# One row of cross and heads per chunk, the states of a batch together, and another prologue in a linear-attention tower

## The edit

On TensorE, `states` makes the states of all three chunk ends together, before the attention; VectorE masks and adds them up, and ScalarE and VectorE split them once a batch. Each chunk then has one row: cross of both halves, the four groups of `attend`, and after that the four `weights` of the next chunk, each followed by a piece of filling work. In the prologue, the load of the QKV weights no longer waits for the low-rank factors, the weights have a buffer apart from V, they are summed, centred and split by thirds of the columns, between steps of the low-rank product; dummy matmuls (`keep_warm`) are put between the steps, and VectorE instead of GpSimd zeroes two buffers. Of the rewritten functions only the lines after are shown.

```diff
-        raw_qkv = V[:, :, :].rearrange("p c n -> p (c n)")[:, 0:KD * QKV].rearrange("p (k n) -> p k n", k=KD)
+        raw_qkv = wts[:, :, :, :].rearrange("p a h t -> p (a h t)")[:, 0:KD * QKV]\
+            .rearrange("p (k n) -> p k n", k=KD)
...
+            nc.gpsimd.memset(warm[:, :], 1.0).then_inc(s_warm, 1)
...
-            for x in (k_group, q_group):
-                last = nc.gpsimd.memset(x[:, :, :].bitcast(F32), 0.0)
-            last.then_inc(s_gzero, 1)
...
+            def keep_warm(n):
+                for _ in range(n):
+                    mm(ps[:, 5, 0:D], warm[:, 0:P], warm[:, :], start=True, stop=True)
             def turn(dst, src):
...
+                for k in range(KD):
+                    last = mm(ps[:, j, 0:THIRD], ones, raw_qkv[:, k, j * THIRD:(j + 1) * THIRD],
+                              start=(k == 0), stop=(k == KD - 1))
                 last.then_inc(s_wsum, 1)
             def ff_sums():
...
                 if c > 0:
                     pe.wait_ge(s_atlo, done(b, 2 * C, 2 * c - 1 + half))
-                    if half == 0:
-                        pe.wait_ge(s_st, done(b, C - 1, c))
                     if (c, half) == (1, 0):
+                        pe.wait_ge(s_st, done(b, 1, 1))
                         pe.wait_ge(s_qgrp, done(b, 1, 1))
                     for i in range(2):
-                        last = mm(heads_ps[:, 4 * half + i:4 * half + 4:2, :], st[:, i * P:(i + 1) * P],
+                        last = mm(heads_ps[:, 4 * half + i:4 * half + 4:2, :], st[:, c - 1, i * P:(i + 1) * P],
                                   q_group[:, 2 * half:2 * half + 2, c * P:(c + 1) * P], start=(i == 0), stop=False)
                     if half == 1:
                         last.then_inc(s_cross, 1)
-                elif b.reg is not None or b.fixed > 0:
-                    pe.wait_ge(s_atlo, done(b + -1, 2 * C, 2 * C - 1 + half))
...
+            def states(b):
+                if b.fixed == 0:
+                    pe.wait_ge(s_vev, C + 2 * (C - 1))
+                else:
+                    pe.wait_ge(s_atlo, done(b + -1, 2 * C, 2 * C))
+                for c in range(C - 1):
+                    for g in range(G):
+                        last = mm(state_ps[32 * g:32 * (g + 1), c, :], k_rep[:, c, 32 * g:32 * (g + 1)],
+                                  V[:, c, g * HG * E:(g + 1) * HG * E], start=True, stop=True,
+                                  tile_position=(0, 32 * g))
                 last.then_inc(s_stmm, 1)
             def attend(b, c, g):
...
-            low_rank()
+            pe.wait_ge(s_warm, 1)
+            keep_warm(4)
             pe.wait_ge(s_cst, 16)
-            w_sums()
+            for stage, j in enumerate((2, 0, 1)):
+                low_rank(stage)
+                w_sums(j)
             b0 = Batch(0)
+            keep_warm(2)
             do_turn_a(b0)
+            keep_warm(2)
             pe.wait_ge(s_lbs, 1)
             for pair in range(2):
                 do_lora(b0, pair)
+            keep_warm(2)
             do_turn_y(0, b0, 0)
-            pe.wait_ge(s_wdone, 1)
+            keep_warm(3)
             qkv(b0, 0)
             do_turn_y(0, b0, 1)
             for n in range(1, C):
...
                 qkv(b0, n)
             ff_sums()
+            def fill(b, c, i, first, last):
                 prev, nxt = b + -1, b + 1
...
+                if c < C - 1 and i > 0:
+                    if (c, i) == (0, 2):
+                        do_turn_y(0, nxt, 1)
+                    if (c, i) == (2, 2) and not first:
+                        do_turn_y(1, prev, 1)
+                    qkv(nxt, 3 * c + i - 1)
+                if not first:
+                    if (c, i) == (1, 3):
+                        do_turn_y(1, prev, 0)
+                    if (c, i) == (2, 3):
+                        do_ffn(prev, 0)
+                    if (c, i) == (3, 3):
+                        do_ffn(prev, 1)
...
                 turn_k(b)
+                if not first:
+                    states(b)
                 step(1)
...
                 step(5)
+                weights(b, 0, 2)
+                step(6)
+                weights(b, 0, 3)
+                if first:
+                    states(b)
+                step(7)
+                if not last:
+                    do_turn_y(0, nxt, 0)
                 for c in range(C):
                     for half in range(2):
+                        cross(b, c, half)
+                    for g in range(G):
+                        attend(b, c, g)
+                    for i in range(G):
+                        if c < C - 1:
+                            weights(b, c + 1, i)
+                        fill(b, c, i, first, last)
                 if not last:
...
+            def states_hi(b):
+                act.wait_ge(s_stsum, done(b, 1, 1))
+                copy(st_hi[:, :, :], st_mask[:, :, :]).then_inc(s_sthi, 1)
...
             act.dma_start(cst[:, :], consts).then_inc(s_cst, 16)
-            act.wait_ge(s_factors, 16 * FACTORS)
             act.dma_start(raw_qkv, wqkv.rearrange("(k p) n -> p k n", p=P)).then_inc(s_wqkv, 16)
             act.wait_ge(s_cst, 16)
             nc.scalar.activation(rden[:, 0:1], cst[:, 0:1], ACT.Silu)
...
             copy(low1[0:4, :], low_ps[0:4, 0:D]).then_inc(s_lowc, 1)
+            def centred_hi(n, j):
+                act.wait_ge(s_wc, n)
+                cols = slice(j * THIRD, (j + 1) * THIRD)
+                copy(wqkv_hi[:, :, cols], raw_qkv[:, :, cols]).then_inc(s_whi, 1)
+            b0 = Batch(0)
+            centred_hi(1, 2)
             act.wait_ge(s_low, 2)
             copy(low2[0:50, :], low_ps[0:50, 0:D]).then_inc(s_lowc, 1)
+            centred_hi(2, 0)
             hi_of_turned(misc[:, 0:P], (s_atp, 1), s_ahi, (s_lball, 1))
+            centred_hi(3, 1)
             y_hi(0, y1_hi, b0, 0)
...
                 left(3, 4)
+                if not first:
+                    states_hi(b)
+                if not first:
+                    q_groups(b)
+                left(5, 6, 7)
+                if not last:
+                    y_hi(0, y1_hi, nxt, 0)
+                if first:
+                    states_hi(b)
+                    q_groups(b)
                 for c in range(C):
                     heads_hi(b, c, 0)
+                    heads_hi(b, c, 1)
...
                     if c < C - 1:
+                        v_copy(nxt, 3 * c)
+                        if c == 0:
+                            y_hi(0, y1_hi, nxt, 1)
+                        if c == 2 and not first:
                             y_hi(1, y2_hi, prev, 1)
+                        v_copy(nxt, 3 * c + 1)
+                        v_copy(nxt, 3 * c + 2)
+                    if c == 1:
+                        if first:
+                            act.wait_ge(s_wo, 16)
+                            copy(wo_hi[:, :, :], raw_wo).then_inc(s_whi, 1)
+                            act.wait_ge(s_ffc, 1)
+                            copy(wff_hi[:, :, :], raw_ff).then_inc(s_whi, 1)
+                        else:
+                            y_hi(1, y2_hi, prev, 0)
+                    if c == 2:
                         keep(b, first)
...
+            def sum_states(b):
+                dve.wait_ge(s_stmm, done(b, 1, 1))
+                tt(st_mask[:, :, :].rearrange("p c (h e) -> p c h e", e=E),
+                   state_ps.rearrange("p c (h e) -> p c h e", e=E),
+                   cst[:, C_HEAD:C_HEAD + HG].unsqueeze(1).unsqueeze(3).to_broadcast([P, C - 1, HG, E]),
+                   ALU.mult).then_inc(s_stm, 1)
+                dve.wait_ge(s_stm, done(b, 1, 1))
+                tt(st_mask[:, 1, :], st_mask[:, 1, :], st_mask[:, 0, :], ALU.add).then_inc(s_stsum1, 1)
+                dve.wait_ge(s_stsum1, done(b, 1, 1))
+                tt(st_mask[:, 2, :], st_mask[:, 2, :], st_mask[:, 1, :], ALU.add).then_inc(s_stsum, 1)
+            def states_to_stack(b, first):
+                if not first:
+                    dve.wait_ge(s_cross, done(b + -1, C - 1, C - 1))
+                dve.wait_ge(s_sthi, done(b, 1, 1))
+                stack(st[:, :, :], st_hi[:, :, :], st_mask[:, :, :], lo_k).then_inc(s_st, 1)
...
             b0 = Batch(0)
+            for x in (k_group, q_group):
+                last = nc.vector.memset(x[:, :, :].bitcast(F32), 0.0)
+            last.then_inc(s_gzero, 1)
             dve.wait_ge(s_lb, 16)
...
+            def centre(n, j):
+                dve.wait_ge(s_wsum, n)
+                w = raw_qkv[:, :, j * THIRD:(j + 1) * THIRD]
+                nc.vector.scalar_tensor_tensor(w, ps[:, j, 0:THIRD].unsqueeze(1).to_broadcast([P, KD, THIRD]),
+                                               -1.0 / D, w, ALU.mult, ALU.add).then_inc(s_wc, 1)
+            def centred_lo(n, j):
+                dve.wait_ge(s_whi, n)
+                cols = slice(j * THIRD, (j + 1) * THIRD)
+                return tt(wqkv_lo[:, :, cols], raw_qkv[:, :, cols], wqkv_hi[:, :, cols].bitcast(F32), ALU.subtract)
```

(207 more changed lines are left out.)

76 lines of the change are left out of this document (22 added, 54 removed).

## What the kernel has to compute

```python
def _L0_tok_ref(x, W, lora_A, lora_B):
    delta = jnp.einsum('dr,rbs->bsd', lora_B, lora_A[:, x]) * SCALING
    return W[x] + delta
def _L0_attn_ref(query, W_Q, W_K, W_V, W_O):
    q, k = (jnp.tanh(jnp.einsum('btd,hdo->btho', query, w)) * (PI / 4) for w in (W_Q, W_K))
    V = jnp.einsum('btd,hde->bthe', query, W_V)
    cos_KV = jnp.cumsum(jnp.cos(k) * V, axis=1)
    sin_KV = jnp.cumsum(jnp.sin(k) * V, axis=1)
    heads = jnp.cos(q) * cos_KV + jnp.sin(q) * sin_KV
    denom = jnp.cos(q) * cos_K + jnp.sin(q) * sin_K + EPS
    return jnp.einsum('deh,bthe->btd', W_O, heads / denom)
...
h = _L0_tok_ref(x, ...)
h = h + _L0_attn_ref(_layernorm(h), ...)
h = h + _L0_ffn_ref(_layernorm(h), ...)
```

## Baseline

| | before |
|---|---|
| time, median of 3 runs | 411.49 us (411.45 to 411.81) |
| the profiled execution | 411.27 us, its span 409.4 us |
| busy share of the span: TensorE, VectorE, ScalarE, GpSimd | 95%, 70%, 47%, 21% |
| one mask of 128x512 on VectorE (128 of them) | 683 ns |
| one at_lo of 128x512 on VectorE (64 of them) | 684 ns |
| issue of the load of the QKV weights | at 4.87 us, 5.5 us to landing |
| issue of the load of the constants, ahead of it on the same queue | at 0.73 us, taking 0.44 us |

### Its profile

One profiled execution on the slowest core, in us unless ns is written; L12 is line 12 of the kernel. 1 busy time (PEld: TensorE's weight loads), 2 busy tenths in 40 slices (PEclk: granted clock), 3 DMA queues, 4 the chain that ended last, 5 costly groups with the idle time before them and its releaser, 6 DMA issues.

```text
span 409.4 us, 8680 instructions
## 1 busy us (share of the span) xinstructions
PE 389.5 (95%) x3296; PEld 337.9 (83%) x3296; DVE 285.0 (70%) x593; ACT 193.3 (47%) x386; POOL 86.9 (21%) x137
## 2 busy tenths in 40 slices
PE   3759999999999999999999999999999999999995
PEld 1358778988899788998899888998889888997894
DVE  3576878578838786478847886479756788267773
ACT  2046766544455345464456345454546445452230
POOL 5610040004400043004400053003410013000242
PEclk9969999999999999999999999999999999999999
DMA  5600010001010020100110010100101000100002
GB/s 194 197 11 2 2 54 2 2 0 41 16 52 2 2 55 0 53 2 26 28 39 14 2 54 2 51 2 12 45 0 53 2 0 2 53 1 2 2 2 102
DMA packets 8274, 12.04 MB, mean 29 GB/s; under 512 B 1050, under 2 KB 6960, under 8 KB 8240
## 3 DMA queue, kind: packets, MB, share of 16 engines
q1 hardware_dynamic: 6288, 5.94, 4.3%
q0 software_dynamic: 1536, 4.33, 3.6%
q10 hardware_dynamic: 416, 1.28, 1.0%
HBM read 7.36 MB, written 4.19 MB: 28 GB/s over the span
## 4 chain that ended last, share of the span: by engine, by line
PE 94%; DVE 2%; ACT 2%; DMA 1%; issue 1%; SPq 0%; ACTq 0%; DVEq 0%
PE ps L369 88%; PE ps L433 4%; PE ps L395 2%; ACT k_group L684 1%; DMA h<-in_ua_t 1%; DVE V L1002 1%; DVE y_lo L886 1%; ACT y_hi L684 0%; DVE h L867 0%; ACT L760 0%; DVE wqkv_lo L996 0%; SPq L259 0%; PE ps L400 0%; ACT h L684 0%; ACT round_hi L684 0%
## 5 line engine op out<-in xcount | busy, mean ns | idle before, releaser
L949 DVE TENSOR_TENSOR wts<-ps,cst 128x512 f32<-128x512 f32 x128 | 82.1, 683 | 6.8 <-PE ps L369 5.7
L684 ACT ACTIVATE at_hi<-ps 128x512 fp32r<-128x512 f32 x64 | 38.3, 598 | 75.6 <-PE ps L369 75.6
L369 PE MATMUL ps<-wo_hi,at_hi 128*128 128x256 f32 x256 | 73.7, 288 | 0.0
L369 PE MATMUL ps<-wo_lo,at_hi 128*128 128x256 f32 x256 | 72.2, 282 | 0.0
L369 PE MATMUL ps<-wo_hi,at_lo 128*128 128x256 f32 x256 | 71.9, 281 | 0.0
L323 POOL TENSOR_TENSOR ln_ve<-ln_mv,cst 128x2 f32<-128x2 f32 (+1 forms) x33 | 6.4, 193 | 301.6 <-DVE ln_mv L879 274.9
L369 PE MATMUL ps<-wts,V 128*64 128x128 f32 x1024 | 70.0, 279 | 0.0
L369 PE MATMUL ps<-wqkv_hi,y_hi 128*128 128x352 f32 x192 | 67.1, 350 | 3.0 <-DVE wqkv_lo L996 2.6
L369 PEld LDWEIGHTS ps<-wts,V 128*64 128x64 f32 x1024 | 54.6, 136 | 16.0 <-issue 11.3
L369 PE MATMUL ps<-wqkv_lo,y_hi 128*128 128x352 f32 x192 | 62.3, 324 | 0.0
L369 PE MATMUL ps<-wqkv_hi,y_lo 128*128 128x352 f32 x192 | 62.1, 324 | 0.0
(11 more groups left out here) (85 smaller groups left out, 619.8 us busy)
## 6 DMA issues: line engine op xcount, KB each, us to landing
out_h<-outb SPq DMA_DIRECT2D x7, 512.0 KB, 2.8
V<-in_wqkv ACTq DMA_DIRECT2D x1, 1056.0 KB, 5.5
outb<-in_wo SPq DMA_DIRECT2D x1, 1024.0 KB, 8.2
emb<-in_table,idx_cur POOLq DMA_INDIRECT x32, 2.8
raw_ff<-in_wff SPq DMA_DIRECT2D x1, 256.0 KB, 2.9
out_h<-outb SPq DMA_DIRECT2D x1, 256.0 KB, 2.1
out_h<-outb SPq DMA_DIRECT2D x2, 128.0 KB, 1.7
cst<-in_consts ACTq DMA_DIRECT2D x1, 198.5 KB, 2.6
```

Of the source, the lines that this page charges most:

```text
L369: return nc.tensor.matmul(*args, skip_group_check=True, **kw)
L684: return nc.scalar.activation(dst, src, ACT.Copy)
L949: tt(wts[:, c % 2, g * HG:(g + 1) * HG, :], ps[:, 5 + n % 2, :].rearrange("p (h t) -> p h t", t=P), causal.unsqueeze(1).to_broadcast([P, H ...
```

## Expected

From the second batch on, TensorE was taken to bound the kernel. From 411.5 us, minus 6 for fewer switches, plus 3 for new waits, minus 6.5 for the prologue gave 402 us, range 396 to 409.

## Measured

Change in run time: +1.3%.

| | before | after |
|---|---|---|
| median of 5 executions | 411.49 us (411.34 to 411.81) | 419.24 us (413.30 to 419.94) |
| ratio after to before, 95% interval | | 1.0134 (1.0099 to 1.0168) |
| the profiled execution, its span | 411.27, 409.4 us | 413.30, 411.4 us |

The kernel became slower. The executions of after spread over 6.6 us where those of before lie within 0.5 us, and the profiled one is the shortest; the ratio leaves out the two longest of after, which lie more than 1.5% above its shortest. A trace shows one execution, so stages inside it are compared, not its end alone.

The account below looks back on a forecast made before the run.

Parts of the forecast that it names:

- the multiplication by eight: All eight batches: 0.8 us gained a batch made 6 us, and 0.3 to 0.6 us of waits made about 3 us.
- The switches of TensorE: TensorE, attention rows: fewer switches between kinds of matmul, 0.17 to 0.2 us a row, save 0.8 us a batch, 6 us.
- The new waits on VectorE: Clumped masks and at_lo on VectorE make TensorE wait 0.3 to 0.6 us more a batch, about 3 us in all.
- the net 3 us: Eight batches: 6 us gained by fewer switches, less about 3 us of new waits.
- The prologue: Before the first batch: earlier weights, centring by thirds and a held clock gain 7 us, of which 6.5 count as kept.
- the clock as held by the dummy matmuls: Prologue: dummy matmuls hold TensorE's clock, for which 1 us more was counted.
- the 19.5 forecast: Prologue: the first projection starts at about 19.5 us instead of 25.50 us.
- The other side: VectorE's clump makes TensorE wait 2.5 us in each batch, 20 us in all, ending at 419 us; slower given 0.09.

## Looking back

### Why the prediction was wrong

I forecast 402 us, faster than the 411.5 us of before; the kernel took 419.24 us (413.3 to 419.9). The main cause is the last batch: from its first key-sum matmul to the end it took 60.8 and 61.5 us in the two traces of the changed kernel (executions of 413.3 and 417.3 us) where before it took 52.7, some 8 to 9 us more. With that batch put back to two rows a chunk and its other work in another order, the copy of h1 later and the second layer norm and the feed-forward spread over two chunks, it took 53.4 us, and the kernel 410.5 us instead of 417.6. The row form itself is not to blame: with that order kept, one row a chunk took 53.3 us there and two rows 53.1 to 53.7. The executions of 418.8 us and more have no trace; of the 4.1 us between the two traced ones, 4.0 lie in the prologue and the two end batches, where TensorE was busy longer with the same work at a lower clock.

**The step that failed** is the multiplication by eight. I priced the gain and the new waits for a batch of the loop, and made of them 6 us and 3 us for eight batches alike. The loop holds six of the eight. The diff has branches of its own for the first and the last batch, and I took both to cost and gain what a batch of the loop does. In the trace of 413.3 us the prologue and the loop gained 3.8 and 4.7 us, and the first and the last batch lost 2.4 and 8.1 us, 10.5 us that the sum did not have. In the last batch there is no projection of a next batch to stand between a weights matmul and its mask, and chains through ScalarE, VectorE and GpSimd showed as waits of TensorE, with matmuls at the lower clock behind them. One such chain was readable from the kernel: the copy of h1 into h2 was put ahead of at_hi (ScalarE's half of the split heads) of chunk 1, and it must wait for GpSimd's bias addition. It waited 7.06 us in the trace. Moving that one copy took 3.6 us off. The rest of the last batch's loss lay, as far as the traces show, in waits for the second layer norm of the batch before, 1.91 and 1.15 us in chunk 0, and in matmuls at the lower clock; which edit of the order took it off, no run parts.

**The switches of TensorE** went the right way, and were too small. I took 0.17 to 0.2 us for the two ends of a row of attention and came to 0.8 us a batch; TensorE's busy time in the loop fell from 281.09 to 271.96 us, 1.5 us a batch. The rows of attention show about 0.56 us of that: two rows of two groups took 2.04 us, one row of four 1.90, and there are four a batch. No run parts the remainder. The Trainium skill, "TensorEngine Tiling (Array Packing)", Key Properties, says that changing the tiling mode drains TensorE. The trace agrees as far as it goes: with fewer rows of 64-wide attention matmuls the same work took less of TensorE's time.

**The new waits on VectorE**, 0.3 to 0.6 us a batch, came out at 0.74 us, the place being right: the third weights matmul of a chunk waits for the mask behind the heads. So the loop gained 0.79 us a batch, 4.7 us in all, more than the net 3 us that I counted over eight batches.

**The prologue** was to gain 6.5 us and gained 3.8 and 2.0 us in the two traces. Two things were mis-sized. The sum has the load of the weights moved to the front and no delay of the low-rank factors loaded beside it; the first matmul on them started at 7.3 us instead of 4.9, and the first sum of the weights stands behind it in TensorE's order. The Trainium skill, "DMA: Bandwidth & Descriptors", Issuing engines are not separate DMA queues, states that transfers started by different engines run on the same 16 DMA engines and interleave. This trace agrees: the 128 KB behind the factors took 4.6 us to land instead of 2.3. And I counted the clock as held by the dummy matmuls. They ended at 4.6 us, TensorE idled until 7.3 us, and one or two thirds of the sums, in another trace all three, took 2.2 to 2.7 us instead of 1.45. With ten dummy matmuls instead of four all thirds took 1.45 us, and the kernel with both end batches mended went from 407.3 to 404.2 us. The prologue's gain was then 4.3 us, still not 6.5: the first projection came at 22.4 us and not at the 19.5 forecast. That remainder is not the clock; the factors' delay of 2.4 us is of its size, but no run takes that delay out.

**The first batch** was not in the sum. It took 44.1 and 45.7 us instead of 41.8: ScalarE's query groups (2.54 us) and the state's hi part stand ahead of at_hi, TensorE waits 2.28 us, and in one of the two traces the clock fell after it. With the query groups earlier and one layer-norm piece later it took 42.9 us.

**The other side** that I named, a wait of 2.5 us for VectorE in each batch ending at 419 us, has the right time by accident: the waits of the loop were 0.74 us.

With the last batch, the first batch and the dummy matmuls changed, the same idea took 404.0 us. That is near the 402 us forecast by other amounts: the loop gained more than I counted and the prologue less. The trade that I priced was sound in the loop; what I left out was the ends.

### What to carry to other kernels

Price the first and the last turn of a pipelined loop apart from the others: the filling work that hides a chain in the middle is missing there, and one misplaced copy at the end (3.6 us) took most of what six turns had gained at 0.8 us each. In an in-order queue, ask of each moved instruction what it waits for and who stands behind it; a cheap instruction that nobody needs soon can stop the engine that everybody needs. If dummy matmuls are to hold the clock, they must last until the awaited data lands: here four ended at 4.6 us and the data came at 7.3. And a load moved to the front can delay the loads beside it: here 128 KB landed after 4.6 us instead of 2.3.

### What the runs showed of the hardware

TensorE's clock made part of the spread of the times. The kernel after has idle stretches of 2.3 to 2.8 us on TensorE in its prologue and first batch, and after the same idle time the clock fell in some executions and not in others: behind the wait of the first batch it stayed at full in the trace of 413.3 us and fell to 0.78 between 50 and 55 us in the trace of 417.3 us. Of the three thirds of the weights' sums, one, two, two, none and three ran at the lower level in the five traces of kernels with the same prologue (four dummy matmuls). When the idle stretch at the start was filled and the first batch's wait was shortened, the executions lay within 0.6 us. The mean granted clock does not order all executions, though: with both end batches mended and four dummy matmuls, one took 404.50 us at 0.996 and one 408.14 us at 0.998, and no trace shows what made the second longer. The Trainium skill, "TensorE: Matmul & The Clock Gate", What's actually happening, says that the same kernel runs a different number of matmuls at the lower clock from execution to execution; these traces agree: one third and two thirds of the sums in the two traces of one kernel.
